# Entry of the second attention's head stage: one product with M for both positions, low parts made in the bank

**Profiler page.** One profiled execution on the slowest core, in us unless ns is written; L12 is line 12 of the kernel. 1 busy time (PEld: TensorE's weight loads), 2 busy tenths in 40 slices (PEclk: granted clock), 3 DMA queues, 4 the chain that ended last, 5 costly groups with the idle time before them and its releaser, 6 DMA issues. The chain is left out here.

```text
span 1323.9 us, 19636 instructions
## 1 busy us (share of the span) xinstructions
PE 1157.7 (87%) x6442; PEld 940.7 (71%) x6442; DVE 763.6 (58%) x1407; ACT 470.7 (36%) x1212; POOL 385.4 (29%) x338
## 2 busy tenths in 40 slices
PE   6998999999978799869899999999999998379920
PEld 5887787777755589548788888888888885279910
DVE  6301656565767344468586566666566677645444
ACT  3201787877763444134321212111121102154400
POOL 3001253544420544144021213222132100155246
PEclk9999999999998799879999999999999999679975
DMA  7000020111127676453121112112111003467467
GB/s 290 0 0 32 1 81 10 70 40 40 41 80 291 200 238 200 166 165 99 40 73 47 49 32 64 48 38 57 32 63 32 24 1 123 179 211 241 174 210 250
DMA packets 57370, 133.53 MB, mean 101 GB/s; under 512 B 9799, under 2 KB 10055, under 8 KB 56144
## 3 DMA queue, kind: packets, MB, share of 16 engines
q1 hardware_dynamic: 44656, 98.98, 22.1%
q0 software_dynamic: 12640, 33.58, 8.8%
HBM read 101.06 MB, written 39.32 MB: 106 GB/s over the span
## 5 line engine op out<-in xcount | busy, mean ns | idle before, releaser
L1721 DVE SCALAR_TENSOR_TENSOR x_sb<-psum,h_small,x_sb 128x512 f32<-128x512 f32 x256 | 191.6, 749 | 15.3
L935 POOL DMA_INDIRECT f_xg<-xn,f_idx x94 | 99.5, 1059 | 168.6 <-DVE f_idx L1096 90.0
L1271 PE MATMUL psum<-f_gu,f_xT 128*128 x752 | 108.4, 291 | 0.5
L548 POOL TENSOR_TENSOR a_prob<-a_prob,a_rsum 128x512 f32<-128x512 f32 x64 | 66.7, 1042 | 140.5 <-DVE a_rsum L478 140.1
L65 PE MATMUL psum<-h_q_hi,b_xT_hi 128*128 128x512 f32 x256 | 101.5, 396 | 1.6 <-DVE h_q_lo L82 1.6
L1271 PEld LDWEIGHTS psum<-f_gu,f_xT 128*128 128x128 f32 x752 | 98.7, 205 | 4.7 <-issue 3.0
L67 PE MATMUL psum<-h_q_hi,b_xT_lo 128*128 128x512 f32 x256 | 100.0, 391 | 0.0
L66 PE MATMUL psum<-h_q_lo,b_xT_hi 128*128 128x512 f32 x256 | 99.8, 390 | 0.0
L412 ACT ACTIVATE a_prob<-a_prob,a_shift 128x128 f32<-128x128 f32 x256 | 99.3, 397 | 0.7
L992 ACT ACTIVATE f_xT<-psum 128x512 f32<-128x512 f32 x94 | 55.9, 595 | 85.8 <-PE psum L1256 85.8
L1708 DVE TENSOR_TENSOR spare<-psum,spare 128x512 f32<-128x512 f32 x64 | 44.3, 692 | 69.5 <-PE psum L67 69.5
(11 more groups left out here) (231 smaller groups left out, 2855.3 us busy)
## 6 DMA issues: line engine op xcount, KB each, us to landing
y<-f_yo SPq DMA_DIRECT2D x94, 256.0 KB, 2.3
f_raw<-in_wB SPq DMA_DIRECT2D x80, 256.0 KB, 2.7
f_raw<-in_wpT SPq DMA_DIRECT2D x8, 1024.0 KB, 5.2
f_yo<-in_down SPq DMA_DIRECT2D x16, 512.0 KB, 4.9
f_gu<-in_gate_up SPq DMA_DIRECT2D x8, 896.0 KB, 9.5
xn<-f_xg SPq DMA_DIRECT2D x24, 256.0 KB, 3.2
out<-x_sb SPq DMA_DIRECT2D x8, 512.0 KB, 4.1
x_sb<-in_x SPq DMA_DIRECT2D x3, 1024.0 KB, 12.5
```

The source lines that it names most:

```text
L548: pool.tensor_tensor(p, p, rsum[:, u % 2, :].unsqueeze(2).broadcast_to([P, HPS, P]), ALU.mult).then_inc(s["normed"], 1)
L935: pool.indirect_dma_start(out=xg[:, j % RING, :], out_offset=None, in_=xn_d, in_offset=bass.IndirectOffsetOnAxis(ap=idx[:, j:j + 1].bitcas ...
L1271: ins = pe.matmul(gu_ps[q % 2][:, j % QUAD, :], xTs[:, j % XT, k * P:(k + 1) * P], gu[:, ds(expert[j], 1), k * PAIR:(k + 1) * PAIR].squeez ...
L1721: dve.scalar_tensor_tensor(xt, psum[:, 4 + r, :], prob[:, t % 2, r:r + 1], xt, ALU.mult, ALU.add).then_inc(s["o_added"], 1)
```

**Old kernel.**

- median of 3 runs: 1326.27 us
- profiled execution: 1325.74 us, its span 1323.9 us
- granted TensorE clock, mean: 0.939
- TensorE matmul busy: 1157.7 us, 87%
- VectorE busy: 763.6 us, 58%
- ScalarE busy: 470.7 us, 36%
- GpSimd busy: 385.4 us, 29%

**Computes.**

```python
x = x + attn_a(layernorm(x))          # conv + 16-head block attention
x = x + ffn(layernorm(x))             # 16 experts, top 2
x = x + attn_b(layernorm(x))          # the stage concerned
x = x + ffn(layernorm(x))

def attn_b(tokens, weight_qkv, weight_proj):     # 32 query heads, 8 kv heads, 128 wide
    qkv = einsum('sbh,ph->sbp', tokens, weight_qkv)   # s = 2, b = 1024, h = 512
    q, k, v = ...                                     # k, v repeated for 4 heads each
    scores = einsum('bhsd,bhtd->bhst', q, k) * 128 ** -0.5
    attn = softmax(where(causal, scores, min))
    out = einsum('bhst,bhtd->bhsd', attn, v)
    return einsum('sbe,he->sbh', out, weight_proj)
```

**Modification.** The difference is taken as xn1 - xn0 in place of xn0 - xn1. Position 1's result is position 0's M product plus the probability-weighted differences of the head stage, so the product of xn1 with M is no longer made, and both positions add the same bank. The transposes leave their accumulation open; once ScalarE has copied the high part, TensorE adds minus the identity times that high part in the same bank (`rest`), and ScalarE copies what is left there as the low part. The transposes alternate between two sets of three banks, and the results between two banks. The product of tile t-1 is interleaved with the subtractions of tile t.

```diff
@@ -1334,6 +1334,7 @@
             return ctx.enter_context(nc.sbuf_tensor("m_" + name, shape, dt))
 
         nident = buf("nident", [P, P])
+        minus = buf("minus", [P, P], F32R)
         M_hi = buf("M_hi", [P, KT, DM], F32R)
         M_lo = buf("M_lo", [P, KT, DM], F32R)
         x0T = buf("x0T_hi", [P, KT, LEN], F32R), buf("x0T_lo", [P, KT, LEN], F32R)
@@ -1343,15 +1344,19 @@
         stats, mv, std, rstd = entry.stats, entry.mv, entry.std, entry.rstd
         y_d = dram["y0"]
 
-        names = "M_made M_sum M_hi M_lo var std nbias xn turned hi lo y_done y_added vec"
+        names = "M_made M_sum M_hi M_lo var std nbias xn turned hi rest lo y_done y_added vec"
         s = {n: sem("m_" + n) for n in names.split()}
         XN0, XN1, DX = range(3)
         M_ps = [psum[:, 4 + c, :] for c in range(KT)]
-        turn_ps = [psum[:, b, :].rearrange("p (k n) -> p k n", k=KT) for b in range(3)]
-        Y_BANKS = 4
-        y_ps = [psum[:, 4 + b, :] for b in range(Y_BANKS)]
+        banks = [psum[:, b, :].rearrange("p (k n) -> p k n", k=KT) for b in range(6)]
+        Y_BANKS = 2
+        y_ps = [psum[:, 6 + b, :] for b in range(Y_BANKS)]
 
         into = (x0T, xT, dT)
+
+        def turn_ps(t, a):
+
+            return banks[3 * (t % 2) + a]
 
         ORDER = [(t + ST * a, c) for t in range(ST) for c in range(TOPK) for a in range(SEQS)]
         PER = TOPK * SEQS
@@ -1395,7 +1400,12 @@
             def high(t):
                 for a in range(3):
                     act.wait_ge(s["turned"], 3 * t + a + 1)
-                    take_hi(act, into[a][0][:, :, t * P:(t + 1) * P], turn_ps[a]).then_inc(s["hi"], 1)
+                    take_hi(act, into[a][0][:, :, t * P:(t + 1) * P], turn_ps(t, a)).then_inc(s["hi"], 1)
+
+            def low(t):
+                for a in range(3):
+                    act.wait_ge(s["rest"], 3 * t + a + 1)
+                    take_hi(act, into[a][1][:, :, t * P:(t + 1) * P], turn_ps(t, a)).then_inc(s["lo"], 1)
 
             for c in range(KT):
                 act.wait_ge(s["M_sum"], c + 1)
@@ -1406,6 +1416,8 @@
                 if t < ST:
                     root(t)
                     norm(t)
+                if t:
+                    low(t - 1)
 
         @block.vector
         def _(dve):
@@ -1438,20 +1450,14 @@
                 dve.scalar_tensor_tensor(nbias[:, cols], mv[:, cols, 0], -1.0, rstd[:, cols],
                                          ALU.mult, ALU.mult).then_inc(s["nbias"], 1)
 
-            def low(t, parts):
-                for a in parts:
-                    dve.wait_ge(s["hi"], 3 * t + a + 1)
-                    cols = slice(t * P, (t + 1) * P)
-                    take_lo(dve, into[a][1][:, :, cols], turn_ps[a], into[a][0][:, :, cols]).then_inc(s["lo"], 1)
-
             def add(t):
+                dve.wait_ge(s["y_done"], t + 1)
                 for a in range(SEQS):
-                    n = SEQS * t + a
-                    dve.wait_ge(s["y_done"], n + 1)
-                    dve.tensor_tensor(x_sb[:, t + ST * a, :], x_sb[:, t + ST * a, :], y_ps[n % Y_BANKS],
+                    dve.tensor_tensor(x_sb[:, t + ST * a, :], x_sb[:, t + ST * a, :], y_ps[t % Y_BANKS],
                                       ALU.add).then_inc(s["y_added"], 1)
 
             mark(dve.tensor_scalar(nident[:, :], ident[:, :], -1.0, None, ALU.mult))
+            mark(dve.tensor_scalar(minus[:, :], ident[:, :], -1.0, None, ALU.mult))
             dve.wait_ge(s["M_made"], 1)
             for c in range(KT):
                 dve.tensor_tensor(M[:, c, :], M[:, c, :], M_ps[c], ALU.add).then_inc(s["M_sum"], 1)
@@ -1463,12 +1469,7 @@
                 if t < ST:
                     combine(t)
                     moments(t)
-                if 1 <= t <= ST:
-                    low(t - 1, range(1))
-                if t < ST:
                     scales(t)
-                if 1 <= t <= ST:
-                    low(t - 1, range(1, 3))
                 if t >= 2:
                     add(t - 2)
 
@@ -1478,29 +1479,38 @@
                 for a in range(3):
                     if a < DX:
                         pe.wait_ge(s["xn"], 2 * t + a + 1)
-                    if t:
-                        pe.wait_ge(s["lo"], 3 * t - 2 + a)
+                    if t >= 2:
+                        pe.wait_ge(s["lo"], 3 * (t - 2) + a + 1)
                     for c in range(KT):
-                        cols = slice(c * P, (c + 1) * P)
+                        cols, out = slice(c * P, (c + 1) * P), turn_ps(t, a)[:, c, :]
                         if a < DX:
-                            ins = pe.transpose(turn_ps[a][:, c, :], xn[:, t % 2, a, cols], ident[:, :])
+                            ins = pe.matmul(out, xn[:, t % 2, a, cols], ident[:, :], start=c == 0, stop=False,
+                                            is_transpose=True, skip_group_check=True)
                         else:
-                            pe.matmul(turn_ps[a][:, c, :], xn[:, t % 2, XN0, cols], ident[:, :], start=True, stop=False)
-                            ins = pe.matmul(turn_ps[a][:, c, :], xn[:, t % 2, XN1, cols], nident[:, :], start=False, stop=True)
+                            pe.matmul(out, xn[:, t % 2, XN1, cols], ident[:, :], start=c == 0, stop=False, skip_group_check=True)
+                            ins = pe.matmul(out, xn[:, t % 2, XN0, cols], nident[:, :], start=False, stop=False,
+                                            skip_group_check=True)
                     ins.then_inc(s["turned"], 1)
 
-            def result(t):
-                pe.wait_ge(s["lo"], 3 * t + 3)
-                if t == 0:
-                    pe.wait_ge(s["M_lo"], KT)
+            def rest(t, a):
+
+                pe.wait_ge(s["hi"], 3 * t + a + 1)
+                pe.matmul(turn_ps(t, a), minus[:, :], into[a][0][:, :, t * P:(t + 1) * P], start=False, stop=True,
+                          skip_group_check=True).then_inc(s["rest"], 1)
+
+            def result(t, c):
+
+                if c == 0:
+                    pe.wait_ge(s["lo"], 3 * t + 1)
+                    if t == 0:
+                        pe.wait_ge(s["M_lo"], KT)
+                    if t >= Y_BANKS:
+                        pe.wait_ge(s["y_added"], SEQS * (t - Y_BANKS) + SEQS)
+                hi, lo = x0T
                 cols = slice(t * P, (t + 1) * P)
-                for a, (hi, lo) in enumerate((x0T, xT)):
-                    n = SEQS * t + a
-                    if n >= Y_BANKS:
-                        pe.wait_ge(s["y_added"], n - Y_BANKS + 1)
-                    for c in range(KT):
-                        ins = product3(pe, y_ps[n % Y_BANKS], hi[:, c, cols], lo[:, c, cols], M_hi[:, c, :], M_lo[:, c, :],
-                                       c == 0, c == KT - 1)
+                ins = product3(pe, y_ps[t % Y_BANKS], hi[:, c, cols], lo[:, c, cols], M_hi[:, c, :], M_lo[:, c, :],
+                               c == 0, c == KT - 1)
+                if c == KT - 1:
                     ins.then_inc(s["y_done"], 1)
 
             for g in range(M_SHARES, KVB):
@@ -1509,14 +1519,17 @@
                     ins = pe.matmul(M_ps[c], entry.xn[:, g % GT, c * P:(c + 1) * P], raw[:, g % GT, :],
                                     start=g == M_SHARES, stop=g == KVB - 1, skip_group_check=True)
             ins.then_inc(s["M_made"], 1)
-            pe.wait_ge(s["vec"], 1)
+            pe.wait_ge(s["vec"], 2)
             for t in range(ST + 1):
+                if t == 1:
+                    pe.wait_ge(s["M_sum"], KT)
                 if t < ST:
                     turn(t)
-                if t:
-                    if t == 1:
-                        pe.wait_ge(s["M_sum"], KT)
-                    result(t - 1)
+                for c in range(KT):
+                    if t:
+                        result(t - 1, c)
+                    if t < ST and c:
+                        rest(t, c - 1)
 
 
 
```

**Forecast.** TensorE, busy 8.00 of 8.00 us, was taken as the limit. About 6 us over the tiles plus the shorter end made 10 to 11 us: 1326.3 - 10.8 = 1315.5 us, between 1310.5 and 1320.5, faster by over 0.2% at 0.91.

**Outcome.** The kernel now needs 1.1% less time.

| | before | after |
|---|---|---|
| median | 1325.40 us (4 runs) | 1311.45 us (4 runs) |
| range | 1323.61 to 1326.44 | 1309.83 to 1311.66 |
| ratio | | 0.9890, 95% interval 0.9875 to 0.9905 |
| profiled execution, its span | 1325.74, 1323.9 us | 1311.66, 1309.9 us |
| TensorE, VectorE, ScalarE busy | 1157.7, 763.6, 470.7 us | 1137.8, 750.4, 481.7 us |

What follows compares the result with a forecast made beforehand.

Steps and rivals of the forecast that it cites:

- TensorE's new load: Second attention's entry, per tile: 12 of 24 products dropped (-2.78), three subtracting passes added (+0.69), about 6.05 us.
- The new rhythm: Tile pipeline: loop through scales, normalizations, turn, product, additions, combine and moments spans two tiles, some 13.8 us, about 6.9 each.
- VectorE's idle time behind the root: Tile pipeline: VectorE stands idle an estimated 0.8 us while ScalarE takes the root.
- VectorE's own work: Tile pipeline: VectorE loses three low parts to ScalarE, leaving 7.34 - 1.8 = 5.5 us of work.
- 1.2 us a tile from the fourth on: Tiles from the fourth on: some 1.2 us gained each, about 6 us with the first three tiles' gain.
- The head loop starts earlier by all of it: Head loop's start: 10 to 11 us earlier, all counting because ScalarE there waits 11.28 us for this stage's end.
- The way to a slower kernel: This stage: TensorE gets gaps, clock near half, 6.05 us a tile becomes about 11; 4 us net slower, 1330 us; slower at 0.03.
- the 0.7 given back: Behind the last turn: the last two additions come together, which gives 0.7 us back.
- The first three tiles hardly gain: Stage's start: granted clock only 0.69 at 580 to 588 us, chain of normalization, turn, root, so hardly any gain.
- The end: Behind the last turn: 10.9 us of products, two tiles of them, become 6.1; joined additions give 0.7 back.

**Why the direction and most of the size were right, and where the size was short.**

**The main cause.** TensorE set the rhythm of this stage, 8.14 us a tile from the fourth on, and half of its products with M are gone while VectorE, which stood close behind (7.34 us busy of 8.00), was relieved of the low parts. The stage, from ScalarE's first high part of M to its first instruction of the head loop, falls from 83.15 to 68.68 us in the profiles, 14.47 us, and the whole program by 14.6 us by the ratio (0.9890, interval 0.9875 to 0.9905). With the dropped products alone the stage took 72.70 us, because VectorE then was busy 7.90 us of 8.00 at 7.49 us a tile; with the moved low parts alone it took 86.25 us and the program was 0.37% slower, because TensorE stayed full at 8.81 us a tile. The products are the gain; the low parts cost 3.1 us by themselves and give another 4.0 us once TensorE has room. Of these 4.0, 0.58 are a difference of clock in the first turn that is not the change's, told below. (A turn is what TensorE does for a tile ahead of its product: the transposes of both positions and of their difference.)

**TensorE's new load, about 6.05 us a tile: right.** Each subtraction takes 0.23 us from start to start; the second tile of the changed kernel, where TensorE ran without a gap at full clock, took 593.99 - 587.91 = 6.08 us from the start of one product to the start of the next.

**The new rhythm, a loop over two tiles of some 13.8 us: right as a sum, with parts that missed both ways.** Measured 13.58 us for two, in steps of 6.18 and 7.39, with VectorE waiting 1.12 us for the product in every second tile. The turn was put at 2.4 us and took 2.65 and 2.91; the product with two subtractions, put at 3.2, took 3.3; VectorE's idle time behind the root, estimated at 0.8 us, is 0.36. VectorE's own work, put at 5.5 us a tile, is 11.52 / 2 = 5.76; the 7.34 us from which it was worked out is that of a window of 8.00 us and not of a tile of 8.14. That the sum is within 0.3 us is in part luck. The forecast's 1.2 us a tile from the fourth on came out as 8.14 - 6.79 = 1.35.

**The head loop starts earlier by all of it: right.** It begins at 636.64 us of the span and not at 652.58. Of these 15.94 us, 1.47 come from executions that differed ahead of the stage. ScalarE, which waited 11.28 us for the end of the stage, now waits 3.70.

**The way to a slower kernel, a TensorE with gaps whose clock stays near half: did not happen.** The granted clock is 1.00 from 583 us to the end of the stage.

**The size was short.** The sum was 10 to 11 us, and 10.8 were taken off the time. Its terms, about 1.2 us up to the fourth tile, 4 x 1.2 over the next four and 4.8 - 0.7 at the end, make 10.1; the 10.8 leave out the 0.7 given back. The stage gave 14.47. The terms that were mis-sized:

- "The first three tiles hardly gain", with only about 1.2 us up to the fourth: measured 4.01 us, 2.81 more. This is the largest miss. The forecast took the half clock there as given, and it was not: the changed kernel's three subtractions stand in the 2.1 us in which TensorE had waited between the first two turns, and the second turn then runs at full clock. With three matmuls that nothing reads put in that gap of the kernel before, the difference in the second turn took 1.70 us and not 3.13, and the steps from the second to the fourth normalization took 1.63 us less; with the subtractions of the first tile moved behind the second turn of the changed kernel it took 3.21 us. So about 1.6 of the 2.81 us are the clock's, an estimate, as it was measured in the kernel before. Between the second and the third normalization the clock is not enough by itself: the change gained 1.53 us there, the filled gap 0.50, and the low parts moved with both products kept all of the 1.53 (5.27 us in place of 6.80). The Trainium skill, page "TensorE: Matmul & The Clock Gate", section "What's actually happening", says that half rate is the default state and activity releases it. The traces agree: in the kernel before the first turn, behind 10.9 us of idle TensorE, was granted 0.50, and 1.00 stood from its end (585 us) until the second turn fell back. Another 0.58 us come from the first turn, whose last matmuls had full clock in this execution of the changed kernel; up to there both kernels issue the same number and kind of instructions, in the kernel with only the low parts moved, which does so too, the first turn was slow (7.55 us to the next normalization), and with TensorE kept busy ahead of the stage this step took 5.31 us before and 5.32 after. So this is not the change's. The 0.6 us that are left no run assigns.
- Four tiles at 1.35 and not 1.2 us: 5.41 in place of 4.8.
- The end: 5.05 us in place of 4.1. The products behind the last turn fell from 10.98 to 6.25 us, as forecast (10.9 and 6.1), and the joined additions gave 0.6 back. What was left out is that the last turn itself had stood in TensorE's queue behind older products: from the last normalization to the first product behind its turn it was 4.69 us before and is 3.77 now, and the turn itself began 2.11 us behind the start of that normalization before and 0.87 now.

**A theory that fell on the way.** That the clock at the very beginning explained the surplus: with TensorE kept busy by 40 small matmuls ahead of the stage in both kernels the stages took 80.64 and 67.00 us, still 13.64 apart. The first turn then was fast in both; the second fell back to half clock in the kernel before.

**What to carry to other kernels.**

When one engine is full and a second stands just behind it, price a change by the loop that is left, not by what each part removes: dropping 12 of 24 products was held up by VectorE at 7.49 us a tile, moving the low parts alone was a loss, and both together gave nearly twice the sum of the two (14.47 us beside 7.35). At the entry of a pipeline, look whether new small work of TensorE falls into a gap between its first bursts; here three subtractions of 0.23 us held the clock for the burst behind them. Count the end of a pipeline separately: the queue in front of the last tile vanishes as well as the work behind it.

**What was not expected of the hardware.**

An idle stretch of 2.1 to 2.2 us of TensorE behind the first turn was followed by half clock in the second, in four of four kernels (one profiled execution of each), even where TensorE had been busy for 9 us ahead of the first (clock 1.00 at 580 to 584 us, 0.58 at 584 to 586). In the same kernel an idle stretch of 1.97 us, between those 9 us and the first turn, cost nothing: the first turn ran at 1.00. In three of the four the fall came only behind the eight transposes of the second turn, which took 1.20 to 1.23 us. With three matmuls of 512 columns in the gap between the two turns, and idle stretches of 0.22 and about 1 us beside them, the second turn was at full clock in four of four.
